# Chunk 0 by halves: two gathers at a time, two spread tiles to a PSUM bank, fills split into a high and a low part

## The chip, the cores and the metric

The kernel runs on the 8 cores of one Trainium2 chip; each core takes 128 of the 1024 rows of the batch and no core talks to another. The metric is the time of one execution on the device in microseconds (us), that of the slowest core.

## What is computed

A batch row has 32 categorical fields. Each field's id picks a row of 32 floats from its table; the 32 rows make a matrix `e` (fields x 32). A compressed interaction network of two layers follows, then a small dense tower.

```python
e = stack([tbl_f[ids[:, f]] for f in range(32)], axis=1)      # (1024, 32, 32)
x0, prev, outs = e, e, []
for W in (filter_0, filter_1):                                 # (1, 1024, 128), (1, 4096, 128)
    z = einsum('bhd,bmd->bhmd', x0, prev)
    z = z.reshape(b, h * m, d)
    cur = relu(einsum('bpd,pn->bnd', z, W[0]))
    prev = cur
    outs.append(cur)
z = concatenate(outs, axis=1).sum(-1)                          # (1024, 256)
h = concatenate([z, dense_ctx], axis=1)
h = maximum(h @ W_top1 + b_top1, 0)
h = maximum(h @ W_top2 + b_top2, 0)
y = h @ W_top3
```

Products that need more accuracy than one pass of the rounded float format gives are split: a value is rounded to a high part and the rest is kept as a low part, and high x low, high x high and low x high are summed.

## The kernel before

A core cuts its 128 batch rows into 8 chunks of 16. In a chunk the 16 rows lie as 4 blocks (`k`) of 4 gathers (`j`), so that a tile of a chunk has 128 partitions and 512 columns.

**Layer 0.** GpSimd gathers the table rows of a chunk with four indirect DMAs. For chunks 1 to 7 SyncE then writes them to a scratch in HBM and reads them back in the layouts that the products need: `e4`, four tiles `eshift` and two tiles `e16`. Chunk 0 does not wait for that way round: TensorE multiplies the gathered rows with seven 0/1 matrices (`SPREADS`, held in `rounded`), which spreads them into PSUM. VectorE multiplies the spread tiles with `e4` (`product`, four tiles, and `product_16`), ScalarE rounds (`round_tile`, `round_16`), VectorE or GpSimd takes the low part (`sub`, `lo_16`), and TensorE contracts with filter 0 (`contract_hi`, `contract_lo`, `contract_16`). Chunk 0 does these steps in two runs of 256 columns (`RUNS` 0 and 1), the other chunks in one of 512. The result is rounded to `c0h` (ScalarE, `round_c0`) and `c0l` (VectorE, `low_c0`).

**Layer 1.** For each chunk `iteration(c)` goes through 32 banks `i`. TensorE fills a PSUM bank with three matmuls of 512 columns (`fill`: `c0h` by `f1l`, `c0h` by `f1h`, `c0l` by `f1h`), in a ring of six banks. The bank is then scaled by the chunk's embedding columns `ecol` and summed, by ScalarE (`scale`, owner "A") or VectorE (`mac`, owner "D"); GpSimd and accumulating DMAs add up what ScalarE scaled (`add`). Tables of numbers say at which bank of `iteration` each engine does a step of the layer 0 of the chunk two further on.

**Filter 1** comes in eight groups of 256 KB in the order of their first use, n = 0 to 7. `load_f1` on SyncE's queue starts the loads: n = 0 to 2 when chunk 0 is gathered, n = 3 behind the scratch writes of chunk 1, n = 4 behind chunk 1's `eshift`, n = 5 to 7 behind its `e16`. ScalarE rounds each group (`high_f1`), VectorE takes the low part (`low_f1`; GpSimd for n = 3). Groups 0 to 3 are rounded ahead of ScalarE's `iteration(0)`; groups 4 to 7 inside it, at the banks of

```python
F1_AT = {4: 9, 5: 13, 6: 15, 7: 20}
```

and VectorE follows two banks later. In chunk 0 the fills of banks 14, 20, 21 and 28 are the first that use groups 4, 5, 6 and 7.

Every engine works its own instructions in the written order; only semaphores tie them together. Ahead of the loop TensorE runs matmuls whose results nobody reads: `WARM` ahead of the spreads and five (`keep_warm(FIRST_WARM)`) ahead of the first fill. The rows below name the line of the source: of before L287 is `load_f1`, L297 the scratch writes, L338 the gathers, L368 GpSimd's accumulating DMAs, L398 GpSimd's part of `low_f1`, L420 `keep_ecol`, L493 `scale`, L538 `high_f1`, L599 `product`, L605 `sub`, L732 filter 0's low part, L737 `low_f1`, and L857 to L859 the three matmuls of `fill`.

Of the kernel before, what the change touches and what calls it, by code (L numbers as in the profile page):

```python
# [61 lines left out]
WARM = 20  # L62
FIRST_WARM = 5
# [20 lines left out]
POOL_LO = [(0, 2), (0, 2)] + [()] * LAST  # L84
# [61 lines left out]
C_ALL = C_IDENT + P  # L146


def build(nc, table, rows, w0, w1, consts, dense_t, wt1, wt2, wt3, bt2, scratch, out):
    with ExitStack() as ctx:  # L150
# [21 lines left out]
        ident = fixed[:, C_IDENT - C_ROW:]  # L172
# [9 lines left out]
        def sums_of(at):  # L182
# [23 lines left out]
        c0 = sb("c0", [P, COLS])  # L206
        c0h = sb("c0h", [P, 2, COLS], F32R)
# [23 lines left out]
        gathered = [sem(f"gathered{c}") for c in range(CHUNKS)]  # L231
        f0_hi, f0_sum, f0_lo, f1_hi, f1_lo = (sem(x) for x in ("f0_hi", "f0_sum", "f0_lo", "f1_hi", "f1_lo"))
# [3 lines left out]
        consts_ready, zeros, warmed, first_dve, first_act, first_spread, first_e4, first_e16 = (  # L236
            sem(x) for x in ("consts_ready", "zeros", "warmed", "first_dve", "first_act", "first_spread",
# [26 lines left out]
        h2_psum = [x[:, 0:BC] for x in free[1:]]  # L264

# [8 lines left out]
        def _(sp):  # L274
# [49 lines left out]
            sp.wait_ge(gathered[0], 16 * GATHERS)  # L324
# [10 lines left out]
        def _(pool):  # L335
            def gather(c, j):

                nc.gpsimd.indirect_dma_start(  # L338
                    emb[:, c, j * D:(j + 1) * D], None, table,
                    bass.IndirectOffsetOnAxis(ap=table_row[:, c, j:j + 1], axis=0)).then_inc(gathered[c], 16)  # L340
# [76 lines left out]
        def _(act):  # L417
# [113 lines left out]
            nc.scalar.activation(y_sb[:], emb_h[0:1, 0:BC].bitcast(F32), ACT.Relu).then_inc(functions_in, 1)  # L531
# [10 lines left out]
            nc.scalar.activation(fixed[:], consts_raw[:, C_ROW:C_ALL], ACT.Copy).then_inc(consts_ready, 1)  # L542
            act.wait_ge(f0_in, 16)
# [9 lines left out]
            act.wait_ge(first_spread, 1)  # L553
            nc.scalar.activation(e4[:, 0], misc[:], ACT.Copy).then_inc(first_e4, 1)
            round_tile(0, 0)
            act.wait_ge(first_spread, SPREADS - 1)
            nc.scalar.activation(e16[:, 0, 0], ring[:, TILES0], ACT.Copy).then_inc(first_e16, 1)
# [27 lines left out]
        def _(dve):  # L585
            def product(r, item):
                c, cols = RUNS[r][0], slice(*RUNS[r][1:])
                if c == 0:
                    dve.wait_ge(first_spread, item + 2)
                    if item == 0:  # L590
                        dve.wait_ge(first_e4, 1)
                    spread = ring[:, item, cols]
# [15 lines left out]
            def product_16(r):  # L608
                c, cols = RUNS[r][0], slice(*RUNS[r][1:])
                if c == 0:  # L610
                    dve.wait_ge(first_spread, SPREADS)
                    dve.wait_ge(first_e16, 1)
                    spread = ring[:, TILES0 + 1, cols]
# [109 lines left out]
            nc.vector.memset(emb_h[:].bitcast(F32), 0.0).then_inc(zeros, 1)  # L723
            nc.vector.memset(emb_l[:].bitcast(F32), 0.0).then_inc(zeros, 1)
            dve.wait_ge(f0_in, 16)
            nc.vector.tensor_tensor(w0a, w0a, w0b, ALU.add).then_inc(f0_sum, 1)
            dve.wait_ge(f0_hi, 1)
# [12 lines left out]
            dve.wait_ge(warmed, 1)  # L740
            dve.wait_ge(gathered[0], 16 * GATHERS)
            for k in (2, 3):
                nc.vector.tensor_copy(emb_h[k * F:(k + 1) * F, k * P:(k + 1) * P],
                                      emb[k * F:(k + 1) * F, 0]).then_inc(first_dve, 1)
            dve.wait_ge(first_dve, 2)
            for k in (2, 3, 0, 1):
                if k < 2:
                    dve.wait_ge(first_act, k + 1)
                own = (slice(k * F, (k + 1) * F), slice(k * P, (k + 1) * P))
                nc.vector.tensor_tensor(emb_l[own], emb[k * F:(k + 1) * F, 0], emb_h[own].bitcast(F32),  # L750
                                        ALU.subtract).then_inc(first_dve, 1)
            for item in range(TILES0):
                product(0, item)
            product(1, 0)
            product_16(0)
            for item in range(TILES0):
                if item not in POOL_LO[0]:
                    sub(0, item)
            lo_16(0)
            low_f1(0)  # L760
            for item in range(1, TILES0):
                product(1, item)
            low_c0(0)
            low_f1(1)
            product_16(1)
# [15 lines left out]
        def _(pe):  # L781
# [9 lines left out]

            def turn_ecol(c):

                pe.wait_ge(gathered[c], 16 * GATHERS)
                if c:
                    pe.wait_ge(c0_ready, c + 2 if c > 1 else 2)
# [47 lines left out]
            def fill(c, i):  # L844
                _, h, k = BANK[c][i]
                at = BANKS1 * c + i
                if i == 0:
                    pe.wait_ge(c0l_ready, c + 2 if c else 1)
                if c == 0:
                    if k == BLOCKS // 2:  # L850
                        pe.wait_ge(c0l_ready, 2)
# [3 lines left out]
                o = ring[:, at % RING]  # L855
                ch, cl = c0h[:, c % 2, k * P:(k + 1) * P], c0l[:, c % 2, k * P:(k + 1) * P]
                pe.matmul(o, ch, f1l[:, h:h + HPB], start=True, stop=False)  # L857
                pe.matmul(o, ch, f1h[:, h:h + HPB], start=False, stop=False)  # L858
                pe.matmul(o, cl, f1h[:, h:h + HPB], start=False, stop=True).then_inc(filled, 1)  # L859

            def iteration(c):
                late = FIRST_LATE if c == 0 else 0
                for i in range(BANKS1):
                    fill(c, i)
# [28 lines left out]
            for n in range(WARM):  # L893
                one = pe.matmul(ring[:, n % RING], emb_h[:, 0:P], emb_h[:], start=True, stop=True)
            one.then_inc(warmed, 1)
# [5 lines left out]
            for n in range(SPREADS + 2):  # L901
                if n < SPREADS:
                    t = places[n]
                    pe.matmul(misc[:] if n == 0 else ring[:, t], rounded[:, t * P:(t + 1) * P], emb_h[:],
                              start=True, stop=False)
                if n >= 2:
                    if n == 2:
                        pe.wait_ge(first_dve, 2 + BLOCKS)
# [127 lines left out]
```

## Time and profile before

| | us |
|---|---|
| median of three runs | 253.56 |
| lowest and highest of them | 253.22, 253.70 |
| the profiled execution | 254.89 |
| its span on the slowest core (core 7) | 252.8 |
| spans of the other cores | 247.6 to 251.1 |
| busy on core 7: TensorE, VectorE, ScalarE, GpSimd | 235.9, 223.8, 201.8, 155.6 |

Times in the rows count from the first instruction of a core. Of the profiled execution 2.1 us lie outside the span.

### The profile page before, as it was taken

The numbers are of one execution on the slowest core, as the hardware profiler recorded it, in microseconds if no ns is written. First come the engines' busy times: TensorE is split into PE (matmuls) and PEld (weight loads), VectorE is DVE, ScalarE is ACT, GpSimd is POOL, SyncE is SP. The second block draws the span as 40 slices with busy tenths as digits, with TensorE's granted clock in tenths as the row PEclk, the third lists the DMA queues.
The fourth block names the chain that finished last, engine by engine and source line by source line (L and its number), as shares of the span: only waits on it lengthen the run. The fifth ranks groups of instructions, "written<-read, shape, count | busy, mean of one in ns | idle before, by whom it ended". The sixth has DMA issues, their size and how long they took to land. (4 is left out here: it accounts for less than half of the span.)

```text
span 252.8 us, 3849 instructions; the slowest of 8 cores (247.6 to 252.8 us)
## 1 busy us (share of the span) xinstructions
PE 235.9 (93%) x1021; PEld 185.2 (73%) x1021; DVE 223.8 (89%) x602; ACT 201.8 (80%) x679; POOL 155.6 (62%) x119
## 2 busy tenths in 40 slices
PE   7599979999999699999999999999999999986696
PEld 6377757888878588786878787877778887864485
DVE  1568999979998999989998999899989997599981
ACT  3357989899799597989799979999799989976601
POOL 4734765653783658684788378835663576788900
PEclk9979999999999979999999999999999999999999
DMA  5346957964975396829864985579554537800000
GB/s 121 71 86 179 263 126 146 233 186 90 191 213 124 76 236 133 193 50 222 187 137 104 212 191 128 110 178 234 128 104 83 83 71 162 239 0 0 0 3 0
DMA packets 19417, 33.45 MB, mean 132 GB/s; under 512 B 2242, under 2 KB 8900, under 8 KB 19396
## 3 DMA queue, kind: packets, MB, share of 16 engines
q0 software_dynamic: 7856, 15.21, 34.4%
q1 hardware_dynamic: 11396, 17.41, 23.0%
q10 hardware_dynamic: 144, 0.59, 0.9%
q8 instruction: 8, 0.13, 0.2%
q14 instruction: 13, 0.11, 0.1%
HBM read 17.61 MB, written 0.92 MB: 73 GB/s over the span
## 5 line engine op out<-in xcount | busy, mean ns | idle before, releaser
L655 DVE SCALAR_TENSOR_TENSOR acc_dve<-ring,ecol,acc_dve 128x128 f32<-128x128 f32 x448 | 122.7, 342 | 7.8 <-ACT acc_pool L493 4.3
L857 PE MATMUL ring<-f1l,c0h 128*128 128x512 f32 x256 | 103.2, 403 | 6.7 <-DVE acc_dve L655 4.4
L859 PE MATMUL ring<-f1h,c0l 128*128 128x512 f32 x256 | 101.5, 397 | 0.0
L858 PE MATMUL ring<-f1h,c0h 128*128 128x512 f32 x256 | 101.4, 396 | 0.0
L493 ACT ACTIVATE scaled_t<-ring,ecol 128x128 f32<-128x128 f32 x322 | 92.7, 418 | 8.5 <-PE ring L859 8.1
L857 PEld LDWEIGHTS ring<-f1l,c0h 128*128 128x128 f32 x256 | 48.4, 189 | 22.9 <-DVE acc_dve L655 7.5
L859 PEld LDWEIGHTS ring<-f1h,c0l 128*128 128x128 f32 x256 | 48.4, 189 | 11.2
L858 PEld LDWEIGHTS ring<-f1h,c0h 128*128 128x128 f32 x256 | 48.5, 189 | 10.3
L368 POOL DMA_DIRECT2D acc_pool<-scaled_t x30 | 31.1, 1045 | 32.0 <-ACT scaled_t L493 29.7
L370 POOL TENSOR_TENSOR acc_pool<-acc_pool,scaled_t 128x1024 f32<-128x1024 f32 (+2 forms) x23 | 41.7, 1814 | 11.8 <-DMA acc_pool<-scaled_t 9.0
L493 ACT ACTIVATE acc_pool<-ring,ecol 128x128 f32<-128x128 f32 x128 | 41.4, 398 | 3.1 <-PE ring L859 3.1
L338 POOL DMA_INDIRECT emb<-in_table,table_row x32 | 34.8, 1088 | 8.1 <-issue 7.5
L377 POOL TENSOR_TENSOR acc_pool<-acc_pool,acc_dve 128x1024 f32<-128x1024 f32 x7 | 18.6, 2663 | 11.6 <-DVE acc_pool L668 11.6
L449 ACT ACTIVATE hi<-prod 128x512 fp32r<-128x512 f32 (+1 forms) x36 | 21.4, 614 | 5.0 <-DVE prod L599 4.8
L599 DVE TENSOR_TENSOR prod<-eshift,e 128x512 f32<-128x512 f32 x28 | 25.3, 923 | 0.0
L493 ACT ACTIVATE acc_dve<-ring,ecol 128x128 f32<-128x128 f32 x64 | 20.6, 385 | 4.3 <-PE ring L859 3.7
L605 DVE TENSOR_TENSOR lo<-prod,hi 128x512 fp32r<-128x512 f32 (+1 forms) x32 | 20.9, 659 | 0.1
L493 ACT ACTIVATE w_raw<-ring,ecol 128x128 f32<-128x128 f32 x62 | 18.0, 393 | 3.3 <-PE ring L859 3.1
L370 POOL TENSOR_TENSOR acc_pool<-acc_pool,w_raw 128x1024 f32<-128x1024 f32 (+2 forms) x5 | 9.4, 1885 | 6.7 <-DMA acc_pool<-scaled_t 6.5
L832 PE MATMUL acc<-hi,f0l 128*128 128x512 f32 (+1 forms) x32 | 12.5, 394 | 0.4 <-ACT hi L449 0.4
L838 PE MATMUL acc<-lo,f0h 128*128 128x512 f32 (+1 forms) x32 | 12.2, 395 | 0.6 <-DVE lo L605 0.6
L624 DVE TENSOR_TENSOR x<-p,x 32x512 fp32r<-32x512 f32 (+1 forms) x9 | 12.0, 1329 | 0.3
(118 smaller groups left out, 210.7 us busy)
## 6 DMA issues: line engine op xcount, KB each, us to landing
acc_pool<-scaled_t POOLq DMA_DIRECT2D x18, 512.0 KB, 5.6
eshift<-scratch SPq DMA_DIRECT2D x28, 256.0 KB, 5.4
e<-scratch SPq DMA_DIRECT2D x21, 256.0 KB, 4.6
acc_pool<-scaled_t POOLq DMA_DIRECT2D x12, 256.0 KB, 8.3
w_raw<-in_w SPq DMA_DIRECT2D x8, 256.0 KB, 5.4
acc_pool<-w_raw POOLq DMA_DIRECT2D x3, 512.0 KB, 5.4
scratch<-emb SPq DMA_DIRECT2D x14, 64.0 KB
w_raw<-in_wt SPq DMA_DIRECT2D x1, 768.0 KB
```

The lines of the kernel that those rows point to most:

```text
L338: nc.gpsimd.indirect_dma_start(emb[:, c, j * D:(j + 1) * D], None, table, bass.IndirectOffsetOnAxis(ap=table_row[:, c, j:j + 1], axis=0)). ...
L368: nc.gpsimd.dma_start(s, more, accum_op=ALU.add).then_inc(dma_added[at % SUMS], 16)
L370: nc.gpsimd.tensor_tensor(s, s, more, ALU.add).then_inc(pool_added, 1)
L377: nc.gpsimd.tensor_tensor(s[:, :, 0:2], s[:, :, 0:2], acc_dve[:, c % 2], ALU.add).then_inc(joined, 1)
L449: nc.scalar.activation(hi[:, item, cols], prod[:, item, cols], ACT.Copy).then_inc(hi_ready, 1)
L493: one = nc.scalar.activation(into, ring[:, bank, x * N:(x + 1) * N], ACT.Copy, scale=ecol[:, c, k * F + h + x:k * F + h + x + 1])
L599: nc.vector.tensor_tensor(prod[:, item, cols], spread, e4[:, c % 2, cols], ALU.mult).then_inc(prod_ready, 1)
L605: nc.vector.tensor_tensor(lo[:, item, cols], prod[:, item, cols], hi[:, item, cols].bitcast(F32), ALU.subtract).then_inc(lo_ready, 1)
L655: nc.vector.scalar_tensor_tensor(out=acc, in0=t, scalar=e, in1=acc, op0=ALU.mult, op1=ALU.add).then_inc(mac_done, 1)
L857: pe.matmul(o, ch, f1l[:, h:h + HPB], start=True, stop=False)
L858: pe.matmul(o, ch, f1h[:, h:h + HPB], start=False, stop=False)
L859: pe.matmul(o, cl, f1h[:, h:h + HPB], start=False, stop=True).then_inc(filled, 1)
```

## The change

The two gathers of half a chunk get a semaphore of their own, and chunk 0's batch rows are numbered so that the columns of a half come from two gathers. One VectorE multiplication per half (`set_apart`) puts the gathered rows into block columns with the zeros between them; it takes the place of the two zeroed tiles and of the copies of single blocks. ScalarE rounds the half (`round_first`), VectorE takes the rest (`low_first`). TensorE spreads a half at a time, in matmuls of 256 columns, two spread tiles to a bank (`first_place`), and the second half's spreads stand among the first half's contractions. `e4` and `e16` of chunk 0 are copied by halves too. VectorE takes all four low parts of run 0 (before, GpSimd took two). The embedding columns of chunk 0 come from four narrow matmuls behind run 0 (`first_ecol`) in place of one transpose. `fill` is cut into `fill_high` (two matmuls, waits for `c0h`) and `fill_low` (one, waits for `c0l`); in chunk 0 the high parts of banks 0 and 1 go ahead of the low part of bank 0. `WARM` goes from 20 to 18 and the five matmuls ahead of the first fill go away.

```diff
-WARM = 20
-FIRST_WARM = 5
+WARM = 18
-POOL_LO = [(0, 2), (0, 2)] + [()] * LAST
+POOL_LO = [(), (0, 2)] + [()] * LAST
...
+        def first_place(x, t):
+            if t == SPREADS - 1:
+                return ring[:, 3, 0:HALF] if x else misc[:, 0:HALF]
+            bank = 2 if t >= TILES0 else 4 * x + t // 2
+            return ring[:, bank, t % 2 * HALF:(t % 2 + 1) * HALF]
...
-            sp.wait_ge(gathered[0], 16 * GATHERS)
+            for x in range(2):
+                sp.wait_ge(first_gathered[x], 16 * GATHERS // 2)
...
+            def round_first(x):
+                cols = slice(x * HALF, (x + 1) * HALF)
+                act.wait_ge(first_apart, x + 1)
+                nc.scalar.activation(emb_h[:, cols], apart[:, cols], ACT.Copy).then_inc(first_hi, 1)
...
-            act.wait_ge(warmed, 1)
-            act.wait_ge(gathered[0], 16 * GATHERS)
-            for k in (0, 1):
-                nc.scalar.activation(emb_h[k * F:(k + 1) * F, k * P:(k + 1) * P], emb[k * F:(k + 1) * F, 0],
-                                     ACT.Copy).then_inc(first_act, 1)
...
+            keep_first_e4(1)
+            keep_first_e16(1)
+            high_f1(0)
+            round_c0(0)
             keep_ecol(0)
-            for n in range(2):
-                high_f1(n)
-            round_tile(1, 0)
-            round_c0(0)
-            for item in range(1, TILES0):
+            high_f1(1)
+            for item in range(TILES0):
                 round_tile(1, item)
...
+            def set_apart(x):
+                cols, js = slice(x * HALF, (x + 1) * HALF), GATHERS // 2
+                dve.wait_ge(first_gathered[x], 16 * js)
+                own = [P, js, BLOCKS, D]
+                nc.vector.tensor_tensor(
+                    apart[:, cols].rearrange("p (j k d) -> p j k d", j=js, k=BLOCKS),
+                    emb[:, 0, x * js * D:(x + 1) * js * D].rearrange("p (j d) -> p j d", d=D).unsqueeze(2).to_broadcast(own),
+                    row_of_col.unsqueeze(1).unsqueeze(3).to_broadcast(own), ALU.mult).then_inc(first_apart, 1)
...
-            def fill(c, i):
+            def fill_high(c, i):
                 _, h, k = BANK[c][i]
                 at = BANKS1 * c + i
                 if i == 0:
-                    pe.wait_ge(c0l_ready, c + 2 if c else 1)
+                    pe.wait_ge(c0h_ready, c + 2 if c else 1)
...
-                pe.matmul(o, cl, f1h[:, h:h + HPB], start=False, stop=True).then_inc(filled, 1)
+
+            def fill_low(c, i):
+                _, h, k = BANK[c][i]
+                if i == 0:
+                    pe.wait_ge(c0l_ready, c + 2 if c else 1)
+                if c == 0 and k == BLOCKS // 2:
+                    pe.wait_ge(c0l_ready, 2)
+                pe.matmul(ring[:, (BANKS1 * c + i) % RING], c0l[:, c % 2, k * P:(k + 1) * P], f1h[:, h:h + HPB],
+                          start=False, stop=True).then_inc(filled, 1)
...
             pe.wait_ge(consts_ready, 2)
-            pe.wait_ge(first_act, 2)
-            pe.wait_ge(first_dve, 2)
             places = [SPREADS - 1, *range(SPREADS - 1)]
...
+            spread_high(0, places)
+            spread_low(0, places)
             pe.wait_ge(f0_lo, 3)
-            for item in range(TILES0):
+            contract_hi(0, 0)
+            spread_high(1, places[:-2])
+            spread_low(1, places[:-2])
+            for item in range(1, TILES0):
                 contract_hi(0, item)
...
             contract_16(0)
-            pe.wait_ge(ecol_ready, 1)
-            keep_warm(FIRST_WARM, misc[:])
+            first_ecol()
```

How the instructions of TensorE stand at the end of chunk 0's layer 0, ahead of and behind the first fill. Before (`acc` and `misc` are the sums of runs 0 and 1, `ring` the six banks):

```order
L838 MATMUL acc<-lo,f0h 128x256 x4
L842 MATMUL acc<-x,f 128x256
L889 MATMUL misc<-f0h 128x512 x5
L857 MATMUL ring<-f1l,c0h 128x512
L858 MATMUL ring<-f1h,c0h 128x512
L859 MATMUL ring<-f1h,c0l 128x512
L832 MATMUL misc<-hi,f0l 128x256
```

Changed, at the same place:

```order
L879 MATMUL acc<-lo,f0h 128x256 x4
L883 MATMUL acc<-x,f 128x256
L830 MATMUL misc<-fixed,c 128x32 x4
L901 MATMUL ring<-f1l,c0h 128x512
L902 MATMUL ring<-f1h,c0h 128x512
L901 MATMUL ring<-f1l,c0h 128x512
L902 MATMUL ring<-f1h,c0h 128x512
L910 MATMUL ring<-f1h,c0l 128x512
L873 MATMUL misc<-hi,f0l 128x256
```

The five matmuls without a reader are gone, four narrow ones stand there instead, and two high parts go ahead of the first low part.

ScalarE's instructions from run 0's last rounding to the first scaled bank. Before (`f1h` is `high_f1`, `c0h` is `round_c0`, `hi` is `round_tile`):

```order
L456 ACTIVATE x<-p 128x256
L420 ACTIVATE ecol<-misc 128x128
L538 ACTIVATE f1h<-w_raw 128x512 x2
L449 ACTIVATE hi<-prod 128x256
L461 ACTIVATE c0h<-acc 128x256
L449 ACTIVATE hi<-prod 128x256 x3
L456 ACTIVATE x<-p 128x256
L538 ACTIVATE f1h<-w_raw 128x512 x2
L493 ACTIVATE acc_dve<-ring,ecol 128x128 x2
```

Changed:

```order
L469 ACTIVATE x<-p 128x256
L565 ACTIVATE e<-ring 128x256
L570 ACTIVATE e<-ring 128x256
L551 ACTIVATE f1h<-w_raw 128x512
L474 ACTIVATE c0h<-acc 128x256
L433 ACTIVATE ecol<-misc 128x128
L551 ACTIVATE f1h<-w_raw 128x512
L462 ACTIVATE hi<-prod 128x256 x4
L469 ACTIVATE x<-p 128x256
L551 ACTIVATE f1h<-w_raw 128x512 x2
L506 ACTIVATE acc_dve<-ring,ecol 128x128 x2
```

Run 0's `c0h` moved ahead of run 1's roundings and behind the copies of the second half's `e4` and `e16`; the groups n = 2 and 3 stand right ahead of the first scaled bank in both.

ScalarE again, in the loop of chunk 0, around the rounding of group n = 5, which is the `f1h` ahead of eight scalings (banks 14 and 15), with group 6 the next. Before:

```order
L449 ACTIVATE hi<-prod 128x512
L538 ACTIVATE f1h<-w_raw 128x512
L493 ACTIVATE scaled_t<-ring,ecol 128x128 x8
L449 ACTIVATE hi<-prod 128x512
L538 ACTIVATE f1h<-w_raw 128x512
```

Changed:

```order
L462 ACTIVATE hi<-prod 128x512
L551 ACTIVATE f1h<-w_raw 128x512
L506 ACTIVATE scaled_t<-ring,ecol 128x128 x8
L462 ACTIVATE hi<-prod 128x512
L551 ACTIVATE f1h<-w_raw 128x512
```

Nothing moved here but the line numbers.

## Rows read from the trace of the kernel before

**Rows 1.** Timeline, core 7, to the loop's start: start, duration, engine, line [idle before, releaser].

```profile
8.41 0.69 DVE L732 TENSOR_TENSOR f0l<-w_raw,f0h 128x512 fp32r<-128x512 f32 x1
...
21.16 0.50 PE L857 MATMUL ring<-f1l,c0h 128*128 128x512 f32 x1 [0.51 <-DVE c0l L630]
...
23.99 0.61 ACT L493 ACTIVATE acc_dve<-ring,ecol 128x128 f32<-128x128 f32 x2
...
24.16 1.42 POOL L398 TENSOR_TENSOR f1l<-w_raw,f1h 128x512 fp32r<-128x512 f32 x1 [2.45 <-ACT f1h L538]
```

**Rows 2.** Timeline of SyncE's DMA issues, core 7.

```profile
16.62 1.24 SPq L297 DMA_DIRECT2D scratch<-emb  x2
17.91 0.52 SPq L287 DMA_DIRECT2D w_raw<-in_w  x1
...
24.89 1.51 SPq L287 DMA_DIRECT2D w_raw<-in_w  x3
```

**Rows 3.** Issue to landing of line L287: the issue at 17.91, then at 24.89.

```profile
DMA to landing us min/median/max: 3.3/3.3/3.3
...
DMA to landing us min/median/max: 11.9/11.9/11.9
```

**Rows 4.** Core 7, grouped by form, 10 to 26 us: count | busy, mean ns.

```profile
L338 POOL DMA_INDIRECT emb<-in_table,table_row x4 | 3.8, 947 | 1.0 <-issue 0.8
...
L599 DVE TENSOR_TENSOR prod<-ring,e 128x256 f32<-128x256 f32 x8 | 3.1, 420 | 2.6 <-PE ring L910 2.6
...
L605 DVE TENSOR_TENSOR lo<-prod,hi 128x256 fp32r<-128x256 f32 x4 | 1.9, 507 | 0.1
```

**Rows 5.** Timeline, core 7, around filter groups 5 and 6, to the chunk's end.

```profile
32.02 1.32 POOL L368 DMA_DIRECT2D acc_pool<-scaled_t  x1 [1.19 <-ACT scaled_t L493]
...
36.85 0.63 ACT L538 ACTIVATE f1h<-w_raw 128x512 fp32r<-128x512 f32 x1 [1.00 <-DMA w_raw<-in_w]
...
37.39 2.15 ACT L493 ACTIVATE scaled_t<-ring,ecol 128x128 f32<-128x128 f32 x8
...
39.91 0.68 ACT L538 ACTIVATE f1h<-w_raw 128x512 fp32r<-128x512 f32 x1
...
40.62 0.69 DVE L737 TENSOR_TENSOR f1l<-w_raw,f1h 128x512 fp32r<-128x512 f32 x1 [0.17 <-ACT f1h L538]
...
41.37 0.50 PE L857 MATMUL ring<-f1l,c0h 128*128 128x512 f32 x1 [0.30 <-DVE f1l L737]
...
51.62 0.37 ACT L420 ACTIVATE ecol<-misc 128x128 f32<-128x128 f32 x1
```

**Rows 6.** Timeline, core 4, the same places as rows 1 and 5.

```profile
19.13 0.50 PE L857 MATMUL ring<-f1l,c0h 128*128 128x512 f32 x1 [0.53 <-DVE c0l L630]
...
29.97 1.32 POOL L368 DMA_DIRECT2D acc_pool<-scaled_t  x1 [1.18 <-ACT scaled_t L493]
...
36.93 0.63 ACT L538 ACTIVATE f1h<-w_raw 128x512 fp32r<-128x512 f32 x1 [3.13 <-DMA w_raw<-in_w]
...
41.45 0.51 PE L857 MATMUL ring<-f1l,c0h 128*128 128x512 f32 x1 [0.96 <-DVE f1l L737]
...
51.70 0.37 ACT L420 ACTIVATE ecol<-misc 128x128 f32<-128x128 f32 x1
```

**Rows 7.** Timeline, core 0, the same places.

```profile
34.08 0.51 PE L857 MATMUL ring<-f1l,c0h 128*128 128x512 f32 x1 [2.44 <-DVE f1l L737]
...
35.81 0.63 ACT L538 ACTIVATE f1h<-w_raw 128x512 fp32r<-128x512 f32 x1 [0.29 <-DMA w_raw<-in_w]
...
52.11 0.37 ACT L420 ACTIVATE ecol<-misc 128x128 f32<-128x128 f32 x1
```

**Rows 8.** A stretch of core 0: PE, PEld, DVE, ACT, POOL busy, PEclk, DMA share, GB/s.

```profile
34.50:37.90 3.40, 3.40 (x10) 2.63 (x9) 2.97 (x8) 3.10 (x11) 3.10 (x3) 0.50 0.55 119
```

**Rows 9.** A stretch of core 7, the same columns.

```profile
41.40:60.00 18.60, 18.60 (x81) 15.10 (x82) 16.96 (x53) 17.35 (x62) 9.00 (x6) 1.00 0.79 191
```

**Rows 10.** Timeline of GpSimd, core 7: a gather of chunk 2.

```profile
29.39 1.45 POOL L338 DMA_INDIRECT emb<-in_table,table_row  x1 [0.27 <-issue]
```

More of the change, by code:

```diff
@@ L206, in build @@
         c0 = sb("c0", [P, COLS])
+        apart = c0
         c0h = sb("c0h", [P, 2, COLS], F32R)
@@ L231, in build @@
         gathered = [sem(f"gathered{c}") for c in range(CHUNKS)]
+        first_gathered = [sem(f"first_gathered{x}") for x in range(2)]
         f0_hi, f0_sum, f0_lo, f1_hi, f1_lo = (sem(x) for x in ("f0_hi", "f0_sum", "f0_lo", "f1_hi", "f1_lo"))
@@ L732, in _ @@
             nc.vector.tensor_tensor(f0l[:], w0a, f0h[:].bitcast(F32), ALU.subtract).then_inc(f0_lo, 1)
-            def low_f1(n):
-                hs = w1_group(f1_order[n])
-                dve.wait_ge(f1_hi, n + 1)
-                nc.vector.tensor_tensor(f1l[:, hs], w1_raw[:, hs], f1h[:, hs].bitcast(F32),
-                                        ALU.subtract).then_inc(f1_lo, 1)
[L740 to L751, printed above, removed]
-            for item in range(TILES0):
+            for item in range(2):
                 product(0, item)
-            product(1, 0)
+            set_apart(1)
+            for item in range(2, TILES0):
+                product(0, item)
+            low_first(1)
             product_16(0)
             for item in range(TILES0):
-                if item not in POOL_LO[0]:
-                    sub(0, item)
+                sub(0, item)
             lo_16(0)
             low_f1(0)
-            for item in range(1, TILES0):
+            for item in range(2):
                 product(1, item)
             low_c0(0)
+            for item in range(2, TILES0):
+                product(1, item)
+            product_16(1)
             low_f1(1)
-            product_16(1)
             for item in range(TILES0):
@@ L790, in wait_bank, with first_ecol @@
                     pe.wait_ge(scaled, SCALED[c, i])
+            def first_ecol():
+                pe.wait_ge(first_e4, 2)
+                for j in range(BLOCKS):
+                    one = pe.matmul(misc[:, j * F:(j + 1) * F], apart[:, j * P:(j + 1) * P], field_of_row,
+                                    start=True, stop=True)
+                one.then_inc(ecol_turned, 1)
             def turn_ecol(c):
                 pe.wait_ge(gathered[c], 16 * GATHERS)
-                if c:
-                    pe.wait_ge(c0_ready, c + 2 if c > 1 else 2)
+                pe.wait_ge(c0_ready, c + 2 if c > 1 else 2)
                 pe.transpose((acc0 if c > 1 else misc)[:, 0:P], emb[:, c], ident).then_inc(ecol_turned, 1)
@@ L863, in iteration @@
                 for i in range(BANKS1):
-                    fill(c, i)
+                    if i != 1 or c > 0:
+                        fill_high(c, i)
+                    if c == 0 and i == 0:
+                        fill_high(0, 1)
+                    fill_low(c, i)
                     if c < LAST:
@@ L893, in _, with spread_high, spread_low @@
             for n in range(WARM):
-                one = pe.matmul(ring[:, n % RING], emb_h[:, 0:P], emb_h[:], start=True, stop=True)
-            one.then_inc(warmed, 1)
+                pe.matmul(ring[:, n % RING], x16[:, 0:P], x16[:], start=True, stop=True)
+            def spread_high(x, ts):
+                pe.wait_ge(first_hi, x + 1)
+                for t in ts:
+                    pe.matmul(first_place(x, t), rounded[:, t * P:(t + 1) * P], emb_h[:, x * HALF:(x + 1) * HALF],
+                              start=t % 2 == 0, stop=False)
+            def spread_low(x, ts):
+                pe.wait_ge(first_lo, x + 1)
+                for t in ts:
+                    pe.matmul(first_place(x, t), rounded[:, t * P:(t + 1) * P], emb_l[:, x * HALF:(x + 1) * HALF],
+                              start=False, stop=t % 2 == 1 or t == SPREADS - 1).then_inc(first_spread, 1)
             pe.wait_ge(consts_ready, 2)
-            pe.wait_ge(first_act, 2)
-            pe.wait_ge(first_dve, 2)
             places = [SPREADS - 1, *range(SPREADS - 1)]
[L901 to L908, printed above, removed]
-                    t = places[n - 2]
-                    pe.matmul(misc[:] if n == 2 else ring[:, t], rounded[:, t * P:(t + 1) * P], emb_l[:],
-                              start=False, stop=True).then_inc(first_spread, 1)
-            pe.wait_ge(first_e4, 1)
-            turn_ecol(0)
+            spread_high(0, places)
+            spread_low(0, places)
             pe.wait_ge(f0_lo, 3)
-            for item in range(TILES0):
+            contract_hi(0, 0)
+            spread_high(1, places[:-2])
+            spread_low(1, places[:-2])
+            for item in range(1, TILES0):
                 contract_hi(0, item)
+            pe.wait_ge(p16_ready, 1)
+            spread_high(1, places[-2:])
+            spread_low(1, places[-2:])
             for item in range(TILES0):
```

76 lines of the change are left out of this document (53 added, 23 removed).

## The prediction

> **What bounds the kernel now.** I read the timeline of core 7, the slowest, from the start to the first filled banks, then the same places on the other cores, and then the stretches behind them. The reader is to see that two different things bound the two halves of the first 52 us.
>
> Up to the first fill a chain through all engines ends last: gathers, spreads, products, rounding, contraction. The first fill starts at 21.16, released by VectorE's `c0l`; ScalarE rounds groups 2 and 3 and scales the first bank at 23.99 [rows 1]. This chain is what the change shortens.
>
> Further on a load ends last. Group 5's load is issued at 24.89, behind scratch writes that wait for chunk 1's gathers (16.62) [rows 2], and lands 11.9 us later [rows 3], at 36.8. ScalarE stands idle for it and rounds it at 36.85. Then its order holds: eight scalings, a rounded product tile, group 6 at 39.91; VectorE takes group 6's low part at 40.62 (it waited 0.17 us for ScalarE) and TensorE, waiting for that, fills bank 21 at 41.37 [rows 5]. From 41.4 to 60 TensorE has no idle time: 18.60 of 18.60 us busy [rows 9]. So everything behind 41.4 hangs on the landing at 36.8 and nothing on the first fill.
>
> The cores make the test for me. Core 4 starts its first fill at 19.13, two us ahead of core 7, but its group 5 is rounded at 36.93, after 3.13 us of waiting, and chunk 1's `ecol` is kept at 51.70 [rows 6], against 51.62 on core 7 [rows 5]. In seven of the eight cores the two rows lie 14.8 us apart whenever the first fill was; rows 5 and 6 are two of them. A lead of 2 us is worth nothing on core 4.
>
> **The change, part by part.** Its times on core 7, against that execution.
>
> *The front.* Half of chunk 0 can start two gathers ahead of the other, 2 x (0.95 + 0.25) = 2.4 us [rows 4]. What then ends last is VectorE's own list. Filter 0's low part ended at 9.10 [rows 1]; now `set_apart` and `low_first` stand ahead of it, 2 x 0.42, and a wait for the second gather that no row shows and that is under 1 us if gathers land 1.2 us apart: 9.9 to 10.9, say 10.5. Behind it come twelve instructions of 256 columns: four products, `set_apart`, `low_first`, `product_16`, four low parts, `lo_16`. One of them takes 0.42 us with an input from PSUM and 0.51 with both from SBUF [rows 4]; no row shows one with two broadcast inputs, so `set_apart` lies between nothing and twice 0.51, and I take 0.42, the nearest row. Twelve of them at 0.42 are 5.0 us, at 0.51 they are 6.1: `lo_16` ends at 15.5 to 16.6. TensorE's last contraction, ScalarE's `c0h` (behind `e16` and group 0) and VectorE's low part of group 0 (0.69 as in [rows 5]) follow: the first fill at about 17, between 16.5 and 18, so 3 to 4.5 us earlier. The four narrow matmuls have no row; they are bounded by nothing and by four times the 0.5 us of a full one [rows 1], and lie beside group 0's low part. The five matmuls removed and the two warm ones were in front of this chain and give back nothing by themselves.
>
> *The lead shrinks at once.* ScalarE takes group 3 ahead of its loop, as before. That load is issued at 17.91 [rows 2] and lands 3.3 us later [rows 3], at 21.2; no instruction of the change moves it, since SyncE issues it behind chunk 1's gathers. So group 3 is rounded from 21.2 and the first bank scaled at about 21.8 and not at 23.99 [rows 1]: a lead of 2.2 us. Even a front at half its gain would meet this wait.
>
> *And goes to nothing.* ScalarE reaches group 5 some 2.2 us sooner and waits 1.0 + 2.2 = 3.2 us in place of 1.0 [rows 5], as core 4 does. The order of rows there is the same before and behind the change. From 36.85 on ScalarE has the same list, VectorE and TensorE wait for it at the same places, and bank 21 is filled at 41.37. The front's terms: -2.2 us at the first scaled bank, +2.2 at group 5, sum 0. What is late next is nothing: the wait grows by what was gained ahead of it. The cover is 1.0 us wide on the other side too: a front up to 1.0 us slower than now would cost nothing either.
>
> *GpSimd and the queues.* GpSimd loses two low parts of run 0 and takes group 3's low part from about 21.9 in place of 24.16 [rows 1]; so chunk 2's gathers and its first accumulating DMA (32.02 [rows 5]) go out some 2 us sooner, while group 5 is on its way. SyncE's list doesn't move. The price is bounded by nothing and by the landing of one more such DMA's share; the nearest row is core 4's, whose first accumulating DMA goes out at 29.97 and whose group 5 is rounded at 36.93 [rows 6], within 0.1 us of core 7's. I take nothing. VectorE now has more instructions with two SBUF inputs beside GpSimd's first eight gathers; a gather takes 0.95 us [rows 4], and one that ran beside such an instruction 1.45 [rows 10]. If that met a gather of chunk 1, SyncE's list would start up to 0.5 us later and so would group 5's landing: bounds 0 and +0.5, and I take 0, as most gathers with such a neighbour keep to 0.95.
>
> *The skill against the change.* Core 4's row says that an accumulating DMA two us sooner leaves group 5 where it was. The Trainium skill, "DMA: Bandwidth & Descriptors", section "Queues, rings and completion order", says that a DMA engine takes turns among the queues that have work for it, a packet from each. By that rule GpSimd's packets, brought forward, would share the engines with group 5's and make it land later; the row makes the sum +0, the rule makes it more than 0 (case C below).
>
> *The fills.* Splitting `fill` keeps its three matmuls. In chunk 0 the order of two banks changes, ahead of the wait for group 5; in the other chunks `fill_high` waits for `c0h` where `fill` waited for `c0l`, and with TensorE never idle from 41.4 to 60 [rows 9], over the start of chunk 1, there was no wait to shorten. 0. The tail is untouched.
>
> **Sum.** 254.89 + 0 = 254.9 for the profiled execution; that lay 1.3 us above the median of 253.56, to which I hold: **253.6**. A measurement of this kernel can tell about 0.2% from no change, some 0.5 us.
>
> **Rivals.**
>
> *A. The lead is kept.* If group 5 landed earlier, or bank 21 were not what the rest hangs on, the 2.2 us at the first scaled bank would reach the end: 253.6 - 2.2 = 251.4; all of the front's gain would be 253.6 - 4.3 = 249.3. For it: nothing in the order of rows forbids that VectorE and TensorE use the lead. Against it: core 4, and five more cores like it. 16%, nearly all of it nearer 251.4.
>
> *B. TensorE waits longer and loses its clock: slower.* TensorE now stands still ahead of bank 20 (whose ring place is scaled only behind group 5) and again ahead of bank 21. On core 0 a wait of 2.44 us ahead of bank 14 was followed by 3.4 us at a granted clock of 0.50, 1.2 GHz in place of 2.4 [rows 7, 8]; there `ecol` came at 52.11, 16.3 behind group 5 and not 14.8 [rows 7]. That is +1.5: 255.1. It decides itself at the second wait: on core 4 0.96 us ahead of bank 21 [rows 6] left the clock at full. With the lead the wait ahead of bank 20 is about 1.2 us and that ahead of bank 21 1.4, with six matmuls between them, and two waits are not one. The Trainium skill, "TensorE: Matmul & The Clock Gate", section "HAM oscillation — how this bites in real kernels", has this as its pattern, a burst that starts cold behind a wait for a DMA; core 0's rows agree. 12%.
>
> *C. Group 5 lands later*, by GpSimd's earlier DMAs or later gathers: +0.5 to +1.6 (0.5 from the gather above; 1.6 with that and as much as the 1.1 by which group 5 differs between cores 0 and 4 [rows 6, 7]): 254.1 to 255.2. For it: the earlier DMAs; against it: cores 4 and 7. The rule of the skill above would bring this case about. 12%.
>
> *D. The change does what it says and it doesn't matter*: my forecast, 60%: 50% within 0.2%, 6% faster and 4% slower than that by shifts in how GpSimd's adds meet VectorE's products in later chunks.
>
> **How the numbers follow.** Faster: 16 + 6 = 22%. Same: 50%. Slower: 12 + 12 + 4 = 28%. The forecast's own range is 253.1 to 254.1. To leave out no more than 2 in 10 the range takes in B and C, up to 255.2, and the forecast's faster edge, down to 252.6; A stays outside.
>
> **What would show it.** In the changed profile the first fill should start at 16.5 to 18, the first bank be scaled near 21.8, and group 3 be rounded with ScalarE idle ahead of it, released by a load. Group 5 should be rounded at 36.9 ± 0.5 with some 3 us of ScalarE idle ahead of it, bank 21 be filled 4.5 us later, and chunk 1's `ecol` kept 14.8 us after group 5. I am wrong if group 5 is rounded before 36, if bank 21 is filled without waiting, or if the granted clock falls to 0.50 behind banks 20 and 21; and the front is misread if ScalarE comes to group 3 after it landed.

## The result, and the profile after

The changed kernel took 254.45 us (median of 20 executions, 253.40 the lowest), the kernel before 252.86 on the same chip: a ratio of 1.006, 95% interval 1.004 to 1.0079. It is **slower by 0.6%, 1.5 us**. That lies in the range of the prediction and not in its likeliest case, which was no change.

The profiled execution took 254.5 us; its cores' spans are 250.3, 252.7, 249.1, 250.8, 248.8, 251.3, 249.1 and 250.0. The time is that of the slowest core, so I also use the mean span of a core over the executions: 250.5 after, 249.0 before. In the mean each core lost about as much as the time did. Ratios, their intervals and mean spans leave out executions in which a die or the whole run was slow (one of the twenty here; of "changed, e16 cut" below three of seven, at 250.3, 250.7 and 253.6, so that its ratio flatters it), while times are medians of all.

The timeline of core 1, the slowest, answers to [rows 1 and 5] (start, duration, engine, line, operation; in brackets the idle time ahead and what ended it):

```profile
16.28 0.47 PE L901 MATMUL ring<-f1l,c0h 128*128 128x512 f32 x1 [0.41 <-DVE f1l L767]
...
20.24 0.63 ACT L551 ACTIVATE f1h<-w_raw 128x512 fp32r<-128x512 f32 x1 [1.14 <-DMA w_raw<-in_w]
20.77 0.61 ACT L506 ACTIVATE acc_dve<-ring,ecol 128x128 f32<-128x128 f32 x2
...
35.35 0.69 DVE L643 TENSOR_TENSOR p<-e 128x512 f32<-128x512 f32 x1 [2.88 <-DMA e<-scratch]
36.89 0.63 ACT L551 ACTIVATE f1h<-w_raw 128x512 fp32r<-128x512 f32 x1 [4.69 <-DMA w_raw<-in_w]
39.95 0.67 ACT L551 ACTIVATE f1h<-w_raw 128x512 fp32r<-128x512 f32 x1
40.65 0.69 DVE L767 TENSOR_TENSOR f1l<-w_raw,f1h 128x512 fp32r<-128x512 f32 x1 [0.17 <-ACT f1h L551]
41.40 0.50 PE L901 MATMUL ring<-f1l,c0h 128*128 128x512 f32 x1 [0.97 <-DVE f1l L767]
51.64 0.38 ACT L433 ACTIVATE ecol<-misc 128x128 f32<-128x128 f32 x1
```

This is the pattern of the forecast: ScalarE idle ahead of group 3 until its load has landed, idle again ahead of group 5, bank 21 filled 4.51 us behind it, `ecol` 14.75 us behind it. Two sizes lie outside it: the first fill at 16.28 is a little ahead of the 16.5 to 18, and the idle time ahead of group 5 is 4.69 us and not some 3. A lead at the first fill of 4.9 us over core 7 before (2.9 over core 1 before) is gone at 36.89. VectorE also waits 2.88 us for chunk 1's e16, which lands 1.5 us ahead of group 5. Cores 0, 2, 3, 4 and 6 look alike: first fills at 15.9 to 17.0, group 5 at 35.6 to 37.5.

Cores 5 and 7 do not. On core 5, in the same view:

```profile
9.29 0.28 PE L962 MATMUL misc<-emb_l,rounded 128*128 128x256 f32 x1
...
9.40 0.84 PE L962 MATMUL ring<-emb_l,rounded 128*128 128x256 f32 x6
10.51 0.39 ACT L565 ACTIVATE e<-misc 128x256 f32<-128x256 f32 x1 [1.45 <-PE ring L962]
12.65 0.75 DVE L624 TENSOR_TENSOR prod<-ring,e 128x256 f32<-128x256 f32 x2 [2.65 <-remote]
...
14.86 0.38 ACT L570 ACTIVATE e<-ring 128x256 f32<-128x256 f32 x1 [3.97 <-remote]
...
15.70 0.55 PE L873 MATMUL acc<-hi,f0l 128*128 128x256 f32 x1 [5.45 <-ACT hi L462]
...
22.54 0.47 PE L901 MATMUL ring<-f1l,c0h 128*128 128x512 f32 x1 [0.21 <-DVE f1l L767]
```

TensorE has issued all spreads of the first half by 10.0, and ScalarE's second copy, which waits for nothing but these seven matmuls, starts at 14.86. The releaser reads "remote": no instruction of the trace ends just ahead of it. TensorE stands still for 5.45 us, and the first fill comes at 22.54, later than before the change. I call this a late front.

### The profile page after: what moved, and what is told of

Read it like the earlier page. It is cut to its first block and busy times, and to the rows that moved or that the text cites. A ratio compares the mean times of both kernels' runs of the same rounds, so it can differ in the third digit from the quotient of the medians.

```text
span 252.7 us, 3879 instructions; the slowest of 8 cores (248.8 to 252.7 us)
## 1 busy us (share of the span) xinstructions
PE 234.2 (93%) x1035; PEld 184.2 (73%) x1035; DVE 222.1 (88%) x601; ACT 202.5 (80%) x681; POOL 153.6 (61%) x117
## 5 line engine op out<-in xcount | busy, mean ns | idle before, releaser
L383 POOL TENSOR_TENSOR acc_pool<-acc_pool,scaled_t 128x1024 f32<-128x1024 f32 (+2 forms) x23 | 41.8, 1816 | 10.9 <-DMA acc_pool<-scaled_t 8.1
L624 DVE TENSOR_TENSOR prod<-eshift,e 128x512 f32<-128x512 f32 x28 | 24.6, 897 | 0.0
L383 POOL TENSOR_TENSOR acc_pool<-acc_pool,w_raw 128x1024 f32<-128x1024 f32 (+2 forms) x5 | 9.4, 1886 | 8.6 <-DMA acc_pool<-scaled_t 8.4
```

The costliest lines, as they stand in the source:

```text
L383: nc.gpsimd.tensor_tensor(s, s, more, ALU.add).then_inc(pool_added, 1)
L624: nc.vector.tensor_tensor(prod[:, item, cols], spread, e4[:, c % 2, cols], ALU.mult).then_inc(prod_ready, 1)
```

## The experiments

Three theories. **W**: chunk 0 is held by late loads (group 5, e16), so the lead is waited away and nothing else is wrong. **C**: group 5 lands later, because GpSimd's gathers and accumulating transfers go out sooner beside it. **R**: a core's end is settled in chunk 2, by GpSimd's accumulating transfers, and not by chunk 1's start. Two lesser ones: **B**, TensorE's clock falls behind its waits, and **F**, the late fronts.

| kernel | time, us | ratio to before (95%) | mean span of a core | chunk 1's first fill (mean of 8 cores, one profile) |
|---|---|---|---|---|
| before, again | 252.85 | 0.9996 (0.9969 to 1.0022) | 249.0 | 50.2 |
| changed | 254.45 | 1.006 (1.004 to 1.0079) | 250.5 | 51.8 |
| before, fills split | 252.83 | 1.0 (0.9977 to 1.0022) | 249.1 | 50.2 |
| before, early loads | 253.23 | 1.0015 (0.9987 to 1.0044) | 249.5 | 52.3 |
| changed, early loads | 254.84 | 1.0055 (1.0024 to 1.0085) | 250.9 | 53.1 |
| changed, one wait | 254.92 | 1.007 (1.0048 to 1.0093) | 250.9 | 53.0 |
| changed, gathers held | 254.90 | 1.0098 (1.0061 to 1.0134) | 250.9 | 50.0 |
| before, e16 cut | 249.24 | 0.9844 (0.9807 to 0.9882) | 245.8 | 50.2 |
| changed, e16 cut | 250.28 | 0.9861 (0.981 to 0.9912) | 245.2 | 48.6 |
| before, cut from chunk 2 on | 249.59 | 0.9886 (0.9841 to 0.9931) | 246.0 | 50.1 |
| changed, cut from chunk 2 on | 251.28 | 0.9952 (0.9922 to 0.9983) | 247.5 | 50.8 |
| changed, cut in chunk 1 | 252.49 | 0.9992 (0.9967 to 1.0018) | 248.4 | 48.9 |
| changed, cut from chunk 2 on, held | 251.26 | 0.9928 (0.9899 to 0.9956) | 246.7 | 50.5 |

**Control: the kernel before, again.**

> The kernel before, unchanged, to have the spans of all its cores in many executions. Theory W (the lead of the front is waited away at group 5's load, and every core is later by something common): the mean span over cores lies 1.5 us below the changed kernel's 250.5, so near 249. Theory R (a core's end is settled near 60 us, by whether chunk 2's scratch writes are done ahead of GpSimd's accumulating DMA, and the change only moves how often a core meets the late case): the mean lies less than 1 us lower, cores spread from 247 to 253, and GpSimd's two tensor adds of chunk 1 start after 79 on the slow cores and before 78 on the fast ones. Theory F (the front is late on single cores, by late semaphores from TensorE): here too some cores have it, but chunk 1 starts at 49.5 to 51.5 on all.

Every core's mean lies 1.0 to 2.3 us below that of the changed kernel: the loss is common to all cores, not the bad luck of one.

**The fills alone.** `fill` in two parts, bank 1's high part ahead of bank 0's low part, with chunk 0's old waits.

> Of the change only the fills: high and low parts apart, bank 1's high part ahead of bank 0's low part in chunk 0, where the waits of before are kept. The forecast had 0 for this part: 252.9 within 0.5. If the loss of 1.6 us sits in the fills (other chunks' fills wait for c0h and not for c0l), this kernel takes 254.5.

1.0: the fills cost nothing that this run can tell, as forecast. What is lost is in the front, or follows from it.

**Early loads**, in both kernels:

```diff
                 if c == 1:
-                    load_f1(F1_EARLY)
+                    for n in range(F1_EARLY, GROUPS1):
+                        load_f1(n)
...
-                if c == 1:
-                    load_f1(F1_EARLY + 1)
...
-                if c == 1:
-                    for n in range(F1_EARLY + 2, GROUPS1):
-                        load_f1(n)
```

> The changed kernel with groups 3 to 7 of filter 1 loaded at once behind chunk 1's scratch writes, ahead of its eshift and e16. Theory W: group 5 lands by 27 and ScalarE comes to it some 3 us sooner than 36.9, chunk 1's first fill starts 2 to 3 us sooner (48 to 49 and not 51), and if the end hangs on it the time falls by 2 to 3 us, to 251.5 to 252.5. Theory R: chunk 1 starts sooner, but the time falls by less than 1 us or not at all, since GpSimd's adds of chunk 1 are no sooner and VectorE's products beside them make TensorE wait longer at 80 to 86.

> The kernel before with the same five loads moved ahead of chunk 1's eshift and e16. Theory W: group 5's wait of 1.0 us goes (3 us on cores with an early front), chunk 1 starts about 1 to 2 us sooner than 50.8, the time falls by about 1 us, to 252; the difference to the changed kernel with the same loads is the front's lead, 2 us or more. Theory R: within 0.5 us of before, and the two kernels with early loads within 1 us of each other.

Theory W in this form fell: group 5 is rounded at 33.5 to 34.6 on six cores, with no idle time ahead of it, and chunk 1 starts later, not sooner. The wait only moved to chunk 1's eshift, which the five loads now hold up. In the timeline of core 7 of the changed kernel with early loads (L620 the product, L897 the fill):

```profile
28.64 0.69 DVE L620 TENSOR_TENSOR prod<-eshift,e 128x512 f32<-128x512 f32 x1 [3.10 <-DMA eshift<-scratch]
...
33.85 0.79 PE L897 MATMUL ring<-f1l,c0h 128*128 128x512 f32 x1 [4.61 <-DVE f1l L763]
```

Group 4's low part stands behind that product in VectorE's order, so TensorE waits 4.61 us for it, and then (busy time and count of each engine, clock, DMA share) runs at half its clock:

```profile
28.90:32.80 3.90, 0.34 (x2) 0.00 (x0) 3.90 (x11) 3.44 (x11) 1.65 (x2) 1.00 0.65 160
32.80:36.20 3.40, 2.35 (x6) 1.87 (x7) 3.40 (x10) 2.01 (x7) 2.32 (x2) 0.50 0.56 104
```

Seven of its eight cores show a stretch of 0.50 between 31 and 43 us. Theory B holds here; on core 7 the wait ahead of the stretch is 4.61 us.

The change costs as much between the two kernels with early loads as without them: 253.23 to 254.84, and 1.4 us in the mean span, though no core waits for group 5's load. Chunk 1 starts 0.8 us later in the changed one. Whether chunk 1's eshift is held up there by GpSimd's earlier transfers, as group 5 is by theory C, was not tested.

**One wait**: the first half also waits for the second half's gathers (`for y in range(2): dve.wait_ge(first_gathered[y], 16 * js)`).

> The changed kernel, in which the first half of chunk 0 also waits for the second half's gathers: the lead of two gathers is given up (first fill near 18.5 to 19 and not 16.5), all else is kept. Theory W (the lead is worthless, and nothing else is wrong with it): the same 254.5 within 0.4. Theory B (the lead itself costs, since TensorE then waits longer for chunk 1's data and loses its clock): 253 to 253.7. Theory F: the cores with a late front stay as often, chunk 1 starts there at 53 to 55, and the time stays.

It tells little. The first fill came at 20.5 to 22.2 on seven cores and not at 19: TensorE lost its clock in the front behind its wait for the gathers (0.50 from 14.5 to 18.0 on core 0), and on cores 1 and 3 ScalarE was released late as well. More was lost than the lead.

**Gathers held**: one line ahead of chunk 2's gathers on GpSimd, which waits until eight banks are filled.

```diff
+            pool.wait_ge(filled, 8)
             for j in range(GATHERS):
                 gather(2, j)
```

> The changed kernel with chunk 2's gathers on GpSimd held until eight banks are filled, near 25 us, where the kernel before issues them. Theory C (group 5 lands later because GpSimd's gathers and accumulating transfers go out 2 us sooner beside it): group 5 is rounded at 35.8 and not at 36.9, chunk 1 starts about 1 us sooner, the time falls by 0.8 to 1.2 us, to 253.4. Theory W without C: group 5 as before, time 254.5 within 0.4. Theory F: no effect on the cores with a late front, whose group 5 waits for ScalarE.

Half of theory C held. The line holds all of GpSimd's later work, its accumulating transfers too, so it does not tell the two apart. On the seven cores without a late front group 5 is rounded at 35.2 to 36.3, 35.7 in the mean, against 36.8 on six cores of the changed kernel, and chunk 1 starts at 49.6 there. But the time did not fall, as C wanted (253.4): it was 254.90. Chunk 2 gave the gain back.

**Where chunk 2 gives it back.** The timeline of core 1 of the changed kernel (L383 GpSimd's add, L624 the product):

```profile
71.68 1.01 POOL L381 DMA_DIRECT2D acc_pool<-scaled_t  x1
...
80.33 2.42 POOL L383 TENSOR_TENSOR acc_pool<-acc_pool,w_raw 128x1024 f32<-128x1024 f32 x1 [3.96 <-DMA acc_pool<-scaled_t]
81.29 4.82 DVE L624 TENSOR_TENSOR prod<-eshift,e 128x512 f32<-128x512 f32 x2
82.86 2.70 POOL L383 TENSOR_TENSOR acc_pool<-acc_pool,scaled_t 128x1024 f32<-128x1024 f32 x1
...
87.20 0.50 PE L901 MATMUL ring<-f1l,c0h 128*128 128x512 f32 x1 [1.81 <-DVE acc_dve L680]
```

GpSimd's add waits 3.96 us for the accumulating transfer issued at 71.68. Coming late, it and its successor meet two of VectorE's products, which take 4.82 us together (one alone takes 0.68), and TensorE waits 1.81 us. The Trainium skill, "SBUF — State Buffer", section "SBUF: two separate sides", has a VectorE instruction with two SBUF inputs and a GpSimd instruction that reads SBUF share a port pair, which the first to start holds for its whole instruction while the other is blocked; the rows agree. Over the 24 cores of the changed kernel and of two profiles of the one before, chunk 2 took 25.8 to 29.7 us, and with few exceptions it took the longer the later this add came behind chunk 2's first fill: 26.0 us with the add 0.1 us behind it (core 7 of the changed kernel), 29.6 with 3.5 (core 1).

**e16 cut**: four loads of 32 fields in place of two of four repeats; the counts waited for follow (64 in place of 32).

```diff
-                for x in range(2):
-                    sp.dma_start(e16[:, c % 2, x], fields(c, 16 * x, [[0, SHIFTS], [COLS, F]])).then_inc(e16_in, 16)
+                for t in range(SHIFTS):
+                    sp.dma_start(e16[t * F:(t + 1) * F, c % 2],
+                                 fields(c, 0, [[COLS, F], [16 * COLS, 2]])).then_inc(e16_in, 16)
```

> The changed kernel with each chunk's two e16 loads of four repeats cut into four loads of 32 fields each. Three quarters of group 5's packets had landed by 30 us and the last quarter at 36.8, behind e16's packets. Theory W (chunk 0 is held by loads that land late, e16 at 35.3 and group 5 at 36.9): both land by 31 to 32, TensorE no longer waits at 34 to 40, chunk 1 starts 2 to 4 us sooner than 51.8 and the time falls to 251.5 to 253. Theory R (a core's end is settled by GpSimd's accumulating transfers and not by chunk 1's start): chunk 1 starts sooner, TensorE waits as much longer in chunk 2, and the time stays within 0.5 us of 254.5.

> The kernel before with the same cut of e16. Theory W: its group 5 and e16 were late by 1 to 2 us only, so it gains 1 to 2 us (251 to 252) and the change gains more by this cut than the kernel before does; if the front's lead then counts, the changed kernel with this cut is the faster of the two by 1 us or more. Theory R: within 0.5 us of 252.9.

By their ratios both kernels gain 1.4 to 1.6%, and both medians lie below both originals. The DMA view of 24 to 40 us (median us from issue to landing last), core 1 of the changed kernel:

```profile
w_raw<-in_w SPq DMA_DIRECT2D x3, 256.0 KB, 13.7
acc_pool<-scaled_t POOLq DMA_DIRECT2D x2, 256.0 KB, 8.0
```

and core 4 with e16 cut:

```profile
w_raw<-in_w SPq DMA_DIRECT2D x3, 256.0 KB, 8.4
acc_pool<-scaled_t POOLq DMA_DIRECT2D x2, 256.0 KB, 5.9
```

Groups 5 to 7 land in 8.4 us and not 13.7. The Trainium skill, "DMA: Bandwidth & Descriptors", section "Why a DMA increments its semaphore by 16 and not by 1", says that a transfer runs on the largest number of engines, up to 16, that divides the slowest dimension of both its sides: 4 for a load of four repeats, 16 for one of 32 fields. By it the last quarter of group 5 stands behind e16 on four engines. The landings agree: of the sixteen completions of group 5's load on core 1 of the changed kernel twelve came by 28.34, the last four between 34.20 and 36.86.

With the wait out of the way the lead is kept in part. Core 4 of the changed kernel, e16 cut:

```profile
34.20 0.63 ACT L552 ACTIVATE f1h<-w_raw 128x512 fp32r<-128x512 f32 x1 [0.46 <-DMA w_raw<-in_w]
...
48.94 0.37 ACT L434 ACTIVATE ecol<-misc 128x128 f32<-128x128 f32 x1
```

`ecol` 3.2 us sooner than on core 4 before the cut (52.16), chunk 1's first fill 1.7 us ahead of the kernel before with the same cut. On cores 4 to 7 the mean span is 244.4, against 245.7 on the same cores before: there the change is a gain of 1.3 us. On cores 0 to 3 it is 246.0, against 245.9, and in each of the seven executions the slowest core was 1 or 3. The time shows no gain: 250.28 against 249.24.

**The cut in one place.** The same cut from chunk 2 on only (`if c >= 2`), in both kernels, or in chunk 1 only.

> The changed kernel with e16 cut from chunk 2 on and left as it is in chunk 1: the stall of chunk 2 should go (chunk 2 took 26.0 us with the cut, 26 to 29.6 without), the waits of chunk 0 stay. If the loss against the kernel before sits ahead of chunk 1's first fill (theory W with C and F: group 5 rounded at 36.9 and not 35.9, single cores with a late front), it stays here: 1 to 1.5 us slower than the kernel before with the same cut, chunk 1's first fill at 51.0 to 51.8 against 50.2. If the loss sits in chunk 2 (theory R), both take the same within 0.5 us, 250.5 to 251.5.

> The kernel before with the same cut from chunk 2 on: chunk 1 starts at 50.2 as before, chunk 2 takes 26 us on every core, and the spans, 249.1 in the mean, fall by the stall of 1 to 2 us: time 250 to 251.5. Theory R: this is most of the 3.7 us that the full cut gave. Theory W: most of the 3.7 us came from chunk 0, and this gives 1 us at most.

> The changed kernel with e16 cut in chunk 1 alone. Theory W: e16 and group 5 land by 31 to 34, chunk 1's first fill is at 48.6 as with the full cut, and most of the gain is here: 250 to 251.5. Theory R: chunk 1's first fill is at 48.6 too, but TensorE waits in chunk 2 for VectorE's products beside GpSimd's adds, chunk 2 takes 28 to 30 us, and the time stays at 253.5 to 254.5.

This separates the two places. With the cut from chunk 2 on, chunk 2 takes 25.8 to 26.1 us on all 16 cores; core 1 of the changed kernel, same stretch as above:

```profile
72.19 1.03 POOL L386 DMA_DIRECT2D acc_pool<-scaled_t  x1
...
77.18 2.40 POOL L388 TENSOR_TENSOR acc_pool<-acc_pool,w_raw 128x1024 f32<-128x1024 f32 x1 [0.28 <-ACT scaled_t L511]
80.11 2.42 POOL L388 TENSOR_TENSOR acc_pool<-acc_pool,scaled_t 128x1024 f32<-128x1024 f32 x1 [0.53 <-DMA acc_pool<-scaled_t]
81.80 1.87 DVE L629 TENSOR_TENSOR prod<-eshift,e 128x512 f32<-128x512 f32 x2
```

For the kernel before, this cut brings most of what the full one brought (249.59, and 249.24). Yet the change still costs 1.5 us (246.0 to 247.5 in the mean span, 249.59 to 251.28 in time), and theory R does not explain it, since chunk 2 is equal. In the two profiles, whose mean spans lie 1.3 us apart, 0.7 of it sits **ahead of chunk 1's first fill**. Another 0.5 is spread over chunks 1 to 6, which take 25.95 us each in the changed kernel and 25.87 before; the profiles with the full cut show the same (25.97 and 25.86). TensorE does the same matmuls there, and why they take longer is open. R explains why a gain there is not seen: with the cut in chunk 1 alone, chunk 1 starts at 46.7 to 47.5 on five cores, 3 us ahead of the kernel before, and chunk 2 takes 28.2 to 29.8 us on them.

**Held, with the cut from chunk 2 on.**

> The changed kernel with chunk 2's gathers held to 25 us, and with e16 cut from chunk 2 on, so that chunk 2's stall cannot hide what the hold gives. Without the hold this kernel took 251.3 us (its cores 247.5 in the mean, chunk 1's first fill at 51.3 on cores whose group 5 was rounded at 36.9), the kernel before with the cut 249.6 (246.0, 50.1, 36.0). Theory C: group 5 is rounded at 35.7, chunk 1 starts at 49.6 on cores without a late front, the mean span falls to 246.0 to 246.4 and the time to 249.5 to 250.2, the rest being the late fronts. Theory F alone: group 5 moves and the time does not, 251 to 251.6.

Core 2 without the hold (cut from chunk 2 on; L356 the first of chunk 2's gathers):

```profile
22.12 0.96 POOL L356 DMA_INDIRECT emb<-in_table,table_row  x1 [0.15 <-issue]
...
36.81 0.63 ACT L556 ACTIVATE f1h<-w_raw 128x512 fp32r<-128x512 f32 x1 [4.26 <-DMA w_raw<-in_w]
...
52.06 0.38 ACT L438 ACTIVATE ecol<-misc 128x128 f32<-128x128 f32 x1
```

and with it:

```profile
25.91 0.97 POOL L356 DMA_INDIRECT emb<-in_table,table_row  x1 [3.80 <-PE ring L916]
...
35.85 0.63 ACT L557 ACTIVATE f1h<-w_raw 128x512 fp32r<-128x512 f32 x1 [3.31 <-DMA w_raw<-in_w]
...
50.62 0.38 ACT L439 ACTIVATE ecol<-misc 128x128 f32<-128x128 f32 x1
```

Gathers 3.8 us later (and the first accumulating transfer 3.2), group 5 0.96 sooner, `ecol` 1.44 sooner. Core 2 is one of the clearer cases: over the cores without a late front group 5 is rounded at 36.1 with the hold and 36.6 without, and chunk 1 starts at 50.1 and 50.7, where C wanted 35.7 and 49.6. Both pairs of held and unheld profiles together have 35.9 and 36.7, on 13 cores each; the kernel before has 35.9. The mean span falls from 247.5 to 246.7, which is 0.8 of the 1.5 us. On cores 4 to 7 it is 246.3, within 0.3 of the kernel before. But the time stayed, 251.26, where C alone wanted 249.5 to 250.2: cores 1 and 3 have the late fronts (248.2 and 247.8 in the mean, up to 250.7), and the slowest core is the time.

## Why the prediction missed

- **The front.** First fill between 16.5 and 18: 15.9 to 17.0 on six cores, so the sum was right within about a us, on the late side. On two cores it was 20.5 and 22.5, which no step foresaw.
- **Group 3.** ScalarE comes ahead of its load and waits, as written; the first bank is scaled at 20.8 and not 21.8, the load having landed a us sooner than on core 7 before, from whose rows the sum was made.
- **Group 5 takes the lead.** Right: the intermediate values hold to 0.1 us on core 1 (bank 21 4.5 us behind group 5, `ecol` 14.8).
- **"GpSimd and the queues ... I take nothing."** This is the term that failed. Its size is +0.8 to 0.9 and not 0: group 5 is rounded at 36.8 on the cores without a late front, while 24 cores of the kernel before, in three profiles, have 35.9 in the mean. I set the 0 on core 4's row [rows 6] beside core 7's [rows 5], two cores that both lay at the late end, as the eight ranged from 35.6 to 37.2; the mean of all eight, 36.4, already showed that 36.9 was no fixed landing. Rival C was this case, in part: its price, 254.1 to 255.2, holds the result, but with luck, as C's own share is about half of the 1.5 us and as the three runs it was added to (253.56) lay 0.7 above the median of twenty, 252.86. The rule of the Trainium skill that stood beside it in the prediction ("DMA: Bandwidth & Descriptors", section "Queues, rings and completion order") pointed this way. The held gathers agree with it, though no run shows the packets taking turns.
- **The late fronts** are most of the rest: 0.7 us of mean span are left with the gathers held, some 0.5 of it from cores 1 and 3; on the other cores the 0.1 us per chunk is enough to account for what is left. No case had the late fronts.
- **"Everything behind 41.4 hangs on the landing at 36.8"** is true up to chunk 1's first fill only. From there to chunk 3 GpSimd's accumulating transfers can take back almost 4 us (chunk 2 took 25.8 to 29.7); TensorE's 18.60 of 18.60 us busy [rows 9] ended at 60, ahead of that stall. Rival A would hardly have come to 251.4 even with an early load: with the cut in chunk 1 alone five cores start chunk 1 3 us sooner, and the time is 252.49.
- **Rival B.** The clock did fall behind the two waits, on cores 2 and 3, which the prediction had named as a sign that it was wrong. Core 2 (columns as above):

```profile
34.50:39.10 4.60, 1.86 (x7) 0.93 (x6) 2.67 (x6) 2.04 (x7) 0.43 (x1) 1.00 0.53 105
39.10:42.50 3.40, 3.38 (x8) 2.19 (x8) 3.23 (x10) 3.40 (x12) 2.09 (x2) 0.50 0.39 84
```

  Its price was too high: `ecol` comes 15.2 us behind group 5 there and not 14.8, a loss of 0.4 and not 1.5. That TensorE would have waited in part of that stretch anyway is a likely reason, not a shown one.
- **The fills**: 0, as written, as far as the run with the fills alone can tell.

## What to carry to other kernels

A lead counts only up to the next thing that lands on its own clock. Before costing an edit at "hidden by a load", find what the load itself waits behind, and whether the edit sends anything into the same engines sooner: here GpSimd's four gathers and the accumulating transfers behind them, some 2 us sooner than before, cost the load 0.8 us, while the hidden gain was worth nothing. Read such a landing from all cores and not from two, and follow the path to the end: a stall further on can take back a gain, and a transfer laid out over few DMA engines was worth 1.5%, far more than the front.

## What the runs showed beyond that

- In profiles of both fronts some cores of one die get some of TensorE's signals late between 10 and 16 us. On core 5 of the changed kernel ScalarE was released some 4 us behind the matmuls. In the kernel before such gaps are there too, but shorter (VectorE's fourth product on core 3 of the control, whose matmul starts at 13.68; on core 7 there the same product starts as its matmul ends):

```profile
15.21 0.76 DVE L599 TENSOR_TENSOR prod<-ring,e 128x256 f32<-128x256 f32 x2 [1.14 <-PE ring L910]
```

  On that core ScalarE still waited 0.58 us for group 5's load, so the gap was hidden. A first fill behind 18.5 us came on 8 of the 56 cores in seven profiles of kernels with the new front and its lead, always on core 1, 3, 5 or 7. The spans of the other executions fit: with the cut from chunk 2 on, cores 5 and 7 lie 2.0 us above 4 and 6 in the mean on one chip, and with the hold as well cores 1 and 3 lie 1.6 us above 0 and 2 on another; in the kernel before without the cut the same cores lie 0.6 to 0.7 us below their neighbours. Why the signals are late is open.
- The slowest of eight cores sets the time: with e16 cut the change gains 1.3 us on four cores and nothing in the time, as core 1 or 3 came last in every execution.
- With e16 cut, the accumulating transfers and filter loads beside it land 2 to 5 us sooner, although e16 moves the same bytes.
